# The adjacency's loads move from SyncE's queue to GpSimd's

## The diff under test

The loads of tiles 0 to 3 stay on SyncE and get semaphores of their own. The loads of tiles 4 to 31 are issued by GpSimd, in its loop for tile t: behind the reciprocal of tile t-1's sum and ahead of the normalisation of tile t-5, it issues the load of tile t+2, with the same waits for the slot. The data, its type and its place are unchanged.

```diff
+        first_adj_in = [sem(f"first_adj_in{r}") for r in range(NS)]
         adj_in = [sem(f"adj_in{r}") for r in range(NS)]
...
 # SyncE
             def load(t):
-                r = t % NS
-                if t >= NS:
-                    sp.wait_ge(lo_done, turns_to(t - NS))
-                    if flips_to(t - NS):
-                        sp.wait_ge(flip_done, flips_to(t - NS))
-                sp.dma_start(e32[:, r, :].bitcast(i32), adj_v[t]).then_inc(adj_in[r], 16)
+                sp.dma_start(e32[:, t, :].bitcast(i32), adj_v[t]).then_inc(first_adj_in[t], 16)
...
                 turn_lo(t)
-                if t < NT - NS:
-                    load(t + NS)
...
 # GpSimd
+            def load(t):
+                r = t % NS
+                pool.wait_ge(lo_done, turns_to(t - NS))
+                if flips_to(t - NS):
+                    pool.wait_ge(flip_done, flips_to(t - NS))
+                pool.dma_start(e32[:, r, :].bitcast(i32), adj_v[t]).then_inc(adj_in[r], 16)
...
             for t in range(NT):
                 if t >= 1:
                     inv_sum(t - 1)
+                if 2 <= t < NT - 2:
+                    load(t + 2)
                 if t >= 5:
                     normalise(t - 5)
                 if t >= 3:
                     add_x(t - 3)
...
 # VectorE
+            def wait_for_adj(t):
+                if t < NS:
+                    dve.wait_ge(first_adj_in[t], 16)
+                else:
+                    dve.wait_ge(adj_in[t % NS], 16 * (t // NS))
...
             def penalty(t):
-                dve.wait_ge(adj_in[t % NS], 16 * (t // NS + 1))
+                wait_for_adj(t)
```

## The program it belongs to

```python
h = x @ W.T
src = h @ a1
dst = h @ a2
e = leaky_relu(src[:, None] + dst[None, :], negative_slope=0.2)
e = where(adj == 0, -9e15, e)            # adj: 4096 x 4096, int32
h_prime = softmax(e, axis=1) @ h
x = x + h_prime
out = (x - mean(x)) / sqrt(var(x) + 1e-5)
```

## Baseline

| | |
|---|---|
| median of 3 runs | 447.32 us (446.43 to 447.36) |
| the profiled execution | 446.85 us, span 445.1 us |
| TensorE matmul busy | 431.7 us (97%) |
| VectorE, ScalarE, GpSimd busy | 411.6 us (92%), 405.9 us (91%), 269.7 us (61%) |
| granted TensorE clock, mean | 0.998 |
| bytes moved by DMA | 117.84 MB, mean 265 GB/s, all large issues on one queue |
| a load of the adjacency | 2,048 KB, 32 times, median 8.8 us from issue to landing |

### One profiled run, no edit

One profiled execution on the slowest core, in us unless ns is written; L12 is line 12 of the kernel. 1 busy time (PEld: TensorE's weight loads), 2 busy tenths in 40 slices (PEclk: granted clock), 3 DMA queues, 4 the chain that ended last, 5 costly groups with the idle time before them and its releaser, 6 DMA issues. The chain is left out here.

```text
span 445.1 us, 9244 instructions
## 1 busy us (share of the span) xinstructions
PE 431.7 (97%) x3772; PEld 388.7 (87%) x3772; DVE 411.6 (92%) x420; ACT 405.9 (91%) x327; POOL 269.7 (61%) x163
## 2 busy tenths in 40 slices
PE   6999999899999999999999999999999999999995
PEld 5888898789999999999999999999999999988884
DVE  4999999999999999999999899999999999999761
ACT  3959989999999999999999999999999999999930
POOL 0000131457777777777777577677776666699860
PEclk9999999999999999999999999999999999999999
DMA  7993789999999999999999999999999999999995
GB/s 239 400 419 130 130 263 299 295 275 286 263 280 264 249 283 271 289 304 270 280 304 275 277 263 258 290 271 277 267 277 285 284 287 275 288 195 198 205 190 138
DMA packets 166650, 117.84 MB, mean 265 GB/s; under 512 B 149840, under 2 KB 162512, under 8 KB 162512
## 3 DMA queue, kind: packets, MB, share of 16 engines
q1 hardware_dynamic: 166064, 117.26, 99.6%
q10 hardware_dynamic: 544, 0.00, 0.1%
HBM read 75.83 MB, written 4.19 MB: 180 GB/s over the span
## 5 line engine op out<-in xcount | busy, mean ns | idle before, releaser
L343 POOL TENSOR_SCALAR dsum<-den,sigma 128x1 f32<-128x1 f32 x32 | 58.7, 1835 | 132.2 <-ACT e L452 132.2
L587 DVE CUSTOM_DVE_ANT_0 e<-mask,nd_row 128x4096 f32<-128x4096 bf16 x30 | 132.7, 4422 | 0.1
L846 PE MATMUL ps<-h_hi,eT 128*128 128x256 f16 x568 | 125.7, 273 | 2.6 <-DMA eT<-rows 2.1
L847 PE MATMUL ps<-h_lo,eT 128*128 128x256 f16 x568 | 125.7, 272 | 0.0
L864 PE MATMUL ps<-h_hi,eT 128*128 128x256 f16 x456 | 124.3, 273 | 0.0
L866 PE MATMUL ps<-h_hi,eT 128*128 128x256 f16 x456 | 124.3, 273 | 0.0
L865 PE MATMUL ps<-h_lo,eT 128*128 128x256 f16 x456 | 124.3, 273 | 0.0
L358 POOL TENSOR_TENSOR rstd<-veps,powers 128x1 f32<-128x1 f32 x32 | 115.3, 3602 | 10.9 <-DVE veps L634 10.6
L452 ACT ACTIVATE e<-e,ebias 128x4096 f32<-128x4096 f32 x32 | 118.8, 3714 | 2.5
L444 ACT ACTIVATE e<-e,s_col 128x4096 f32<-128x4096 f32 x32 | 118.4, 3702 | 0.0
L614 DVE TENSOR_TENSOR rows<-e,rows 128x2048 f16<-128x2048 f32 (+1 forms) x32 | 72.4, 2262 | 1.3 <-ACT rows L470 1.1
(11 more groups left out here) (79 smaller groups left out, 439.3 us busy)
## 6 DMA issues: line engine op xcount, KB each, us to landing
e<-in_adj_dram SPq DMA_DIRECT2D x32, 2048.0 KB, 8.8
eT<-in_x_dram SPq DMA_DIRECT2D x8, 512.0 KB, 8.7
out_dram<-o_sb SPq DMA_DIRECT2D x32, 128.0 KB, 7.8
xr<-in_x_dram SPq DMA_DIRECT2D x24, 128.0 KB, 8.4
eT<-rows SPq DMA_TRANSPOSE x64, 4.9
early<-in_x_dram SPq DMA_DIRECT2D x1, 1024.0 KB, 10.3
early<-in_L_gnn_W_dram SPq DMA_DIRECT2D x1, 256.0 KB, 3.1
ident<-in_identity_dram SPq DMA_DIRECT2D x1, 64.0 KB, 2.9
```

The source lines that it names most:

```text
L587: nc.vector.tensor_tensor_reduce(out=e32[:, t % NS, :], in0=mask[:], in1=nd_row[:], scale=1.0, scalar=3e38, op0=ALU.add, op1=ALU.min, accu ...
L846: nc.tensor.matmul(sums, hiT[:, j, :], h_hi[:, j, :], start=(j == 0), stop=False)
L847: nc.tensor.matmul(sums, hiT[:, j, :], h_lo[:, j, :], start=False, stop=False)
```

## Forecast, written ahead of the run

The prediction took TensorE to bound the kernel, busy for 97% of the span, with VectorE at 92%. Late loads cost 0.4 us for each of 28 tiles, 11 us, so 447.3 + 11 = 458 us, range 446.5 to 480.

## On the chip

The kernel now needs 19.8% more time.

The changed kernel took 563.03 us in the median of 4 runs (532.35, 539.70, 586.36, 589.93), against 447.34 us before; the ratio is 1.198, with an interval of 1.192 to 1.204. The ratio rests on the two shorter runs, since the kernel scatters far more than before; the profiled execution, 539.70 us, is one of them.

What follows compares the result with a forecast made beforehand.

Steps and rivals of the forecast that it cites:

- Beside it run the transposes, on another queue and the same DMA engines, so many loads should land late.: In the loop, transposes sharing DMA engines use up the loads' slack of about half a microsecond; no separate price.
- 0.4 us for each of 28 tiles, 11 us: Loop cost: root and normalisation behind the load slip into VectorE's next long instruction, delaying the next sum and load.
- 3.8 us more pass: On GpSimd behind the reciprocal, VectorE's subtraction and mask hold off the load's descriptors, so it starts at 210.3, not 206.5.
- Not slower if issuing on GpSimd isn't held off: Load lands at 216, 4 us early; TensorE keeps pace, SyncE's freed queue helps the ramp: 446.5 us; same 0.18, faster 0.12.
- A slack of half a microsecond between a load's landing and its use: Load lands at 219.1 plus 0.5 to 1 us of issue; VectorE reads it at 220.5; slack before was 11.8 us.
- No gain from a freed queue: Taking loads off SyncE's queue removes no pace-setting wait; it can win a microsecond or two at the ramp.

## Afterwards

### Why the prediction was wrong

The direction was right, the size was not: 458 us was forecast, 446.5 to 480, and 563.03 was measured. The direction owes something to luck: the forecast had late loads slow the kernel, and late transposes did.

- **The main cause.** Loads entered on a queue of their own just behind a DMA transpose. In two stretches of the profiled execution, 165 to 225 us and 260 to 318 us, loads and transposes then crawled beside each other (a collapse, below), until TensorE ran out of transposed halves. In the changed kernel transposes took up to 41.9 us to land (7.8 before), and TensorE waited 78.9 us for them; 59.3 of its 92.4 us of idle time lie in the two stretches. Two runs show that the moment does it. With GpSimd still issuing the loads, but about 2.5 us earlier and so ahead of the transpose, the kernel took 465.64 us and no transpose over 11.8. With ScalarE's hardware queue issuing them at the changed kernel's moment, it took 640.52 us, with a transpose of 57.1. With the transposes in place, all twelve executions with late loads on a queue of their own took 520 us or more, and all twelve with early ones, or with late ones on the transposes' queue, took 462 to 475.
- **"Beside it run the transposes, on another queue and the same DMA engines, so many loads should land late."** This step failed: the right place, with the wrong victim and price. It was folded into an estimate of 0.4 us for each of 28 tiles, 11 us, with no price for what the loads do to the transposes. In 15 us of a collapse the engines moved 151 GB/s, against 269 in 15 us outside, and a packet of the transposes' queue took 0.173 us in the mean instead of 0.034. VectorE waited for a load only twice, 26.7 us in all, once in each collapse; TensorE waited 78.9 us for transposes. This is also the term that was mis-sized: the span of the profiled execution grew by 92.7 us where 11 stood. Outside the collapses its size was near, by chance: from 318 to 480 us TensorE waited 7.0 us in 13 tiles, some 0.5 us a tile, and for transposes, not for what late loads held up.
- **"3.8 us more pass" until GpSimd may issue.** This step failed too. The issue took 0.64 us in the median while VectorE ran the subtraction that makes the low part, and only the arithmetic behind it was held off (3.76 us). Where the issue fell into VectorE's mask, at 89.10 us of the changed kernel, it took 1.94 us. The Trainium skill, "SBUF — State Buffer", section "Who interferes with whom", lists `tensor_scalar` among the VectorE operations that can hold the ports shared with GpSimd, and with them the writing of descriptors, for a whole instruction, and has `tensor_tensor` contend only with GpSimd's reads. The trace agrees: the mask is a `tensor_scalar`, and the one issue beside it took 1.94 us; the subtraction is a `tensor_tensor`, and an issue beside it took 0.64. In which mode the mask ran, no run here shows.
- **"Not slower if issuing on GpSimd isn't held off": 446.5 us.** The condition came true, the outcome didn't. The load issued at 224.14 us landed 12.2 us later, still 2.1 us ahead of VectorE's next mask, yet TensorE's pace broke on the transposes, which this branch did not price.
- **A slack of half a microsecond between a load's landing and its use.** Not the limit. With the transposes of the middle tiles left out and the loads as late as ever, loads landed in 8.2 us in the median and TensorE was busy for the whole of 100 to 400 us. That kernel took 458.33 us, and that this is the forecast's number is chance: its excess sits at the start and the end of the loop, where transposes remained, not at 0.4 us a tile.
- **No gain from a freed queue.** That part held: TensorE was busy for 97% of the span before, and no variant was faster. Loads put back on SyncE, equally late, gave 467.09 us; so 4% is about what late loads cost in line with the transposes, and the rest, up to 20% and more, is the conflict of the two queues.

The Trainium skill, "DMA: Bandwidth & Descriptors", section "SWDGE vs HWDGE vs iDMA", says that software- and hardware-made transfers feed different queues inside each DMA engine and that the engine goes round them in turn. The trace agrees that both move in one stretch (53.5% and 60.0% of the engines' time from 225 to 240 us). They also both move in a collapse (40.1% and 88.9% from 180 to 195 us), each with fewer bytes than outside it. A hardware queue in place of the software one, at the same late moment, didn't help.

What goes on inside the DMA engines stays open. Issuing each load as four transfers, with packets a quarter as long, took the ratio only from 1.198 to 1.165, so a transpose waiting for long packets explains a part at most. Nor is it shown what starts a collapse: half of the changed kernel's 28 loads entered 0.6 us behind a high transpose and none of these started one, while two that entered 0.13 and 0.24 us behind did. That the kernel scatters from 532 to 590 us fits a condition of timing between the engines, which no view here resolves.

### What to carry to other kernels

One queue for loads and DMA transposes is more than an order of issue: with all of them on one queue no transpose took longer than 11.9 us to land, even with late loads between them. Before a large transfer moves to a second queue, look in the timeline at which transposes will be running when it enters; loads let in ahead of a tile's transposes cost 4%, the same loads 2.5 us later 20% and more. Read the landing times of what stays on the old queue, not only those of what was moved.

### What was not expected

- In a collapse bandwidth falls instead of being split: 151 GB/s with both queues busy (88.9% and 40.1% of the engines' time), 269 GB/s in a stretch of the same run without the collapse, where both were busy too.
- ScalarE's queue was worse than GpSimd's at much the same moment: 640.52 us (616 to 670) against 563.03 (532 to 590). Why isn't shown.
- A DMA issue on GpSimd got through in 0.64 us beside a VectorE subtraction, while the next GpSimd instruction, beside the rest of the subtraction and the mask behind it, took 3.76 us.
- The clock followed: TensorE's granted clock was 0.80 in the mean from 150 to 200 us, a part of it at 1.2 GHz instead of 2.4, with the engine busy for 28.72 of 50 us; from 225 to 240 us it was 1.00. Over the whole run the products of the transposed high halves took 285 ns in the mean instead of 273.
